# Layer 1: the rounded part of the modulated features is written by ScalarE from PSUM, not by GpSimd

### What does this kernel compute?

```python
h = _layernorm(x) * (1 + ca) + sa                  # per batch: columns "SA", "CA"
x = x + ga * attn(h, wq, wk, wv, wo)               # 32 heads of 16, rope, causal softmax
h = _layernorm(x) * (1 + cb) + sb                  # columns "SB", "CB"
x12 = h @ w12.T + b12; x1, x2 = split(x12)
x = x + gb * ((silu(x1) * x2) @ w3.T + b3)
```

### What was edited?

The high part is written by ScalarE with a second activation of the same PSUM tile, into the fp32r tile instead of `hf`, right behind the plain one. GpSimd keeps the subtraction only. One signal now tells of both writes, and the signal of the low part counts once for each of the four tiles. Both uses, the front's and the feed-forward part's, are changed.

```diff
@@ -141,7 +141,7 @@
         self.bn_done, self.var_ready = S("bn_done", TT), S("var_ready", 1)
         self.ve_ready, self.rs_ready = S("ve_ready", 1), S("rs_ready", 1)
         self.xn_ready, self.lnT_ps = S("xn_ready", 1), S("lnT_ps", 1)
-        self.hf_ready, self.h_ready = S("hf_ready", KT), S("h_ready", 2 * KT)
+        self.hf_ready, self.h_ready = S("hf_ready", KT), S("h_ready", KT)
         self.qk_ps, self.raw_ready = S("qk_ps", 2 * KT), S("raw_ready", KT)
         self.sin_ready, self.cos_ready = S("sin_ready", KT), S("cos_ready", KT)
         self.rp_ready, self.rph_ready, self.rpl_ready = S("rp_ready", KT), S("rph_ready", KT), S("rpl_ready", KT)
@@ -186,12 +186,19 @@
                                  ).then_inc(fr.half_in[i].sem, 16)
 
 
-def high_and_low(pool, fr, high, low_, need, ready, b):
+def features(act, fr, high, col, shift, scale, ready):
+
+    for k in range(KT):
+        for out_ in (fr.hf, high):
+            ins = act.activation(out_[:, k], fr.tpT[:, k], ACT.Identity, bias=col[:, shift * KT + k:shift * KT + k + 1],
+                                 scale=col[:, scale * KT + k:scale * KT + k + 1])
+        ins.then_inc(ready.sem, 1)
+
+
+def remainder(pool, fr, high, low_, need, ready, b):
 
     for k in range(KT):
         wait(pool, need, b, k + 1)
-        pool.tensor_tensor(high[:, k], fr.hf[:, k], fr.one[:].broadcast_to([P, T]), ALU.mult).then_inc(ready.sem, 1)
-        wait(pool, ready, b, 2 * k + 1)
         pool.tensor_tensor(low_[:, k], fr.hf[:, k], high[:, k].bitcast(F32), ALU.subtract).then_inc(ready.sem, 1)
 
 
@@ -203,7 +210,7 @@
         wait(pool, fr.ve_ready, b, 1)
         pool.tensor_tensor(fr.rs[:], fr.ve[:], fr.mhalf[:], ALU.pow).then_inc(fr.rs_ready.sem, 1)
     elif step == "features":
-        high_and_low(pool, fr, fr.hh, fr.hl, fr.hf_ready, fr.h_ready, b)
+        remainder(pool, fr, fr.hh, fr.hl, fr.hf_ready, fr.h_ready, b)
     elif step == "sin":
         s = i % 2
         wait(pool, fr.sin_ready, b, i + 1)
@@ -221,9 +228,7 @@
         wait(act, fr.colA_in, b, 16)
         wait(act, fr.lnT_ps, b, 1)
         before(act, fr.v_ps, b, TT)
-        for k in range(KT):
-            act.activation(fr.hf[:, k], fr.tpT[:, k], ACT.Identity, bias=fr.colA[:, SA * KT + k:SA * KT + k + 1],
-                           scale=fr.colA[:, CA * KT + k:CA * KT + k + 1]).then_inc(fr.hf_ready.sem, 1)
+        features(act, fr, fr.hh, fr.colA, SA, CA, fr.hf_ready)
     elif step == "qk" and i % 2 == 1:
         c, s = i // 2, i // 2 % 2
         if c >= 2:
@@ -314,7 +319,7 @@
             wait(pe, fr.raw_ready, b, i // 2 - 1)
         for k in range(KT):
             if i == 0:
-                wait(pe, fr.h_ready, b, 2 * k + 2)
+                wait(pe, fr.h_ready, b, k + 1)
             c, a = 2 * w + k // 2, k % 2 * D + m * P
             ins = split3(pe, fr.pv[:, i // 2 % 2, i % 2 * T:(i % 2 + 1) * T], fr.high[c][:, a:a + P],
                          fr.low[c][:, a:a + P], fr.hh[:, k], fr.hl[:, k], k == 0, k == KT - 1)
@@ -1148,7 +1153,7 @@
         att_ready = S("att_ready", 2 * KT)
         ath_ready, atl_ready = S("ath_ready", KT), S("atl_ready", KT)
         o_ps, x1_ready, x1b_ready = S("o_ps", 1), S("x1_ready", 1), S("x1b_ready", 1)
-        h2f_ready, h2_ready = S("h2f_ready", KT), S("h2_ready", 2 * KT)
+        h2f_ready, h2_ready = S("h2f_ready", KT), S("h2_ready", KT)
         g_ps, sg_ready, fh_ready = S("g_ps", KT), S("sg_ready", KT), S("fh_ready", KT)
         fhh_ready, fhl_ready, fdown = S("fhh_ready", KT), S("fhl_ready", KT), S("fdown", KT)
         of_ready, xo_ready = S("of_ready", 1), S("xo_ready", 1)
@@ -1313,7 +1318,7 @@
                 if step in FRONT:
                     front_gpsimd(pool, front, step, b, i)
                 elif step == "h2":
-                    high_and_low(pool, front, h2h, h2l, h2f_ready, h2_ready, b)
+                    remainder(pool, front, h2h, h2l, h2f_ready, h2_ready, b)
                 elif step == "weights" and i == W1A - 1:
                     pool.wait_ge(w1_low.sem, W1A)
                     pool.memset(V[:, :, :, HD:2 * HD], 0.0).then_inc(set_up.sem, 1)
@@ -1341,12 +1346,6 @@
             act.copy(identb[:], ident[:]).then_inc(set_up.sem, 1)
             act.copy(maskb[:], mask[:]).then_inc(set_up.sem, 1)
             act.wait_ge(set_up.sem, 5)
-
-            def modulated(col, s, c, ready):
-                for k in range(KT):
-                    act.activation(hf[:, k], tpT[:, k], ACT.Identity,
-                                   bias=col[:, s * KT + k:s * KT + k + 1],
-                                   scale=col[:, c * KT + k:c * KT + k + 1]).then_inc(ready.sem, 1)
 
             def inner_high(b, i):
                 if i >= 2:
@@ -1391,8 +1390,8 @@
                     wait(act, lnT_ps, b, 1)
                     if not last(b):
                         last_ = isinstance(b, int) and b == NB - 2
-                        wait(act, h_ready, b + (1 if last_ else 2), 2 * KT)
-                    modulated(colB, SB, CB, h2f_ready)
+                        wait(act, h_ready, b + (1 if last_ else 2), KT)
+                    features(act, front, h2h, colB, SB, CB, h2f_ready)
                 elif step == "inner":
                     s = i % 2
                     wait(act, g_ps, b, i + 1)
@@ -1622,7 +1621,7 @@
                     for g in range(2):
                         for k in range(KT):
                             if i == 0 and g == 0:
-                                wait(pe, h2_ready, b, 2 * k + 2)
+                                wait(pe, h2_ready, b, k + 1)
                             a = w12col(k) + g * D + i * P
                             ins = split3(pe, bank[:, i, g * T:(g + 1) * T], wh_of(a, P), wl_of(a, P),
                                          h2h[:, k], h2l[:, k], k == 0, k == KT - 1)
```

### What does the profiler show before the change?

How to read it: one execution, slowest core, us unless ns; L and a number is a source line. 1 busy time by engine, 2 the same in 40 slices (tenths; PEclk the granted TensorE clock), 3 DMA queues, 4 the chain that set the end, 5 groups by cost and what they waited for, 6 DMA issues and landing times. The chain is left out here.

```text
span 1678.3 us, 23850 instructions
## 1 busy us (share of the span) xinstructions
PE 1363.6 (81%) x9154; PEld 1020.3 (61%) x9154; DVE 1137.9 (68%) x1036; ACT 719.4 (43%) x1483; POOL 271.7 (16%) x301
## 2 busy tenths in 40 slices
PE   5617689797979798898958178898999999999896
PEld 1215466676757576666746155767677777676665
DVE  4539999999999999999744254545454545453432
ACT  2276465656665655655331133242424242424141
POOL 0000000101010100001030021323232323232112
PEclk9758789999999999899989587999999999999797
DMA  9431111121121121211201627151616152525110
GB/s 376 152 143 51 63 70 64 46 82 50 51 83 62 63 82 63 82 51 45 100 20 57 128 82 128 58 128 45 131 51 133 51 127 56 123 48 122 26 41 19
DMA packets 61881, 140.72 MB, mean 84 GB/s; under 512 B 14400, under 2 KB 32192, under 8 KB 53632
## 3 DMA queue, kind: packets, MB, share of 16 engines
q1 hardware_dynamic: 61824, 139.94, 28.7%
HBM read 113.69 MB, written 25.69 MB: 83 GB/s over the span
## 5 line engine op out<-in xcount | busy, mean ns | idle before, releaser
L939 DVE TENSOR_TENSOR_SCAN l_early<-l_early 128x2048 f32<-128x2048 f32 x64 | 282.8, 4419 | 10.3 <-ACT l_early L782 9.4
L992 PE MATMUL pv<-l_early,fr_ident 128*128 128x256 f32 x1024 | 243.5, 393 | 29.7 <-DVE l_early L945 29.7
L1008 PE MATMUL gu<-l_h2h,w 128*128 128x256 f32 (+1 forms) x704 | 202.2, 321 | 66.4 <-POOL l_h2l L759 33.6
L992 PEld LDWEIGHTS pv<-l_early,fr_ident 128*128 128x128 f32 x1024 | 199.8, 197 | 75.7 <-DVE l_early L945 35.4
L782 ACT ACTIVATE l_early<-l_early,l_A 128x255 f32<-128x255 f32 x512 | 210.5, 500 | 33.4 <-DVE l_early L925 31.5
L1008 PEld LDWEIGHTS gu<-l_h2h,w 128*128 128x128 f32 (+1 forms) x704 | 145.9, 207 | 82.4 <-DVE l_hh L962 39.8
L1008 PE MATMUL gu<-l_h2l,w 128*128 128x256 f32 (+1 forms) x704 | 187.6, 300 | 0.0
L1018 PE MATMUL op<-w,l_hh 128*128 128x512 f32 (+1 forms) x352 | 170.3, 612 | 8.5 <-DVE l_hh L962 8.5
L1425 DVE TENSOR_REDUCE l_nm<-l_bank 128x6 f32<-128x768 f32 x128 | 118.2, 953 | 75.7 <-PE l_bank L1518 74.8
L911 DVE TENSOR_TENSOR l_early<-l_early,shared 128x2048 f32<-128x2048 f32 x64 | 160.0, 2500 | 0.0
L1008 PEld LDWEIGHTS gu<-l_h2l,w 128*128 128x128 f32 (+1 forms) x704 | 146.5, 208 | 4.1 <-issue 3.6
(11 more groups left out here) (188 smaller groups left out, 2707.3 us busy)
## 6 DMA issues: line engine op xcount, KB each, us to landing
shared<-s_bc SPq DMA_DIRECT2D x32, 1024.0 KB, 6.4
fr_late<-s_qk SPq DMA_DIRECT2D x192, 128.0 KB, 6.0
shared<-in_wmod SPq DMA_DIRECT2D x4, 2048.0 KB, 13.0
raw<-in_w SPq DMA_DIRECT2D x8, 1024.0 KB, 13.0
s_qk<-shared SPq DMA_DIRECT2D x32, 256.0 KB, 2.2
s_qk<-fr_rpl SPq DMA_DIRECT2D x32, 256.0 KB, 2.5
shared<-in_w SPq DMA_DIRECT2D x14, 512.0 KB, 4.8
shared<-s_rows SPq DMA_DIRECT2D x24, 256.0 KB, 4.0
```

The costliest lines, as they stand in the source:

```text
L939: dve.tensor_tensor_scan(ws, dA[:, i % DR].rearrange("p n t -> p (n t)"), ws, 0.0, ALU.mult, ALU.add).then_inc(scanned.sem, 1)
L992: ins = pe.matmul(ys[:, k], ident[:], w[:, s, n], start=False, stop=(h == HALF - 1 and k % 2 == 1 and n == NH - 1), skip_group_check=True)
L1008: ins = pe.matmul(gu[0:r, s, g, :], wk, hk, start=(k == 0 and part_ is h2h), stop=last)
```

### How long did it take before?

| | |
|---|---|
| time, median of 3 runs | 1682.19 us (1681.79 to 1689.19) |
| profiled execution: time, span | 1680.04 us, 1678.3 us |
| PE, share of the span busy | 81% |
| DVE | 68% |
| ACT | 43% |
| POOL | 16% |
| PE busy in 1155 to 1239 us, one batch of layer 1 | 77.16 of 84 us |
| ACT, POOL busy in the same stretch | 28.87, 26.81 us |

### Did it help?

Faster: a run takes 1.5% less time than it did.

| | before | after |
|---|---|---|
| median (lowest to highest) | 1684.04 us (1681.79 to 1689.19, 6 runs) | 1658.54 us (1652.43 to 1663.21, 6 runs) |
| ratio, 95% interval | | 0.9845, 0.982 to 0.9871 |
| profiled execution: time, span | 1680.04, 1678.3 us | 1652.43, 1650.6 us |
| mean granted clock of TensorE | 0.908 | 0.923 |

The kernel became 25.5 us faster by the medians.

The account below looks back on a forecast made before the run. The prediction took GpSimd's pairs ahead of the next batch's cosine product as the bound: 13 us from six batches, 1.5 from the tail and 2 from the clock, about 16 off 1682.2, giving 1666 us, range 1653 to 1677.

Parts of the forecast that it names:

- What bounds the stretch: After the previous batch's second normalization: GpSimd's four rounding-and-subtraction pairs delay the next batch's cosine product, holding VectorE's turn 4.62 us.
- GpSimd's step is 2.2 us shorter, 13 us in six batches: GpSimd's pairs after the second normalization: cosine product, turn, maxima and TensorE's restart come 2.2 us earlier, 13 us in all.
- Almost the whole 1.91 us wait should close, and part of the later one stays: TensorE's waits for VectorE's maxima: nearly all of the 1.91 us closes, part of the later 0.62 us stays.
- ScalarE's added work costs nothing: ScalarE's rounding of the rotated part slips about 2 us, but VectorE still subtracts before the turn: no cost.
- The way to a slower kernel, by this subtraction: VectorE's subtraction, delayed by ScalarE, precedes turn and maxima: a microsecond more in six batches, 1688 us; slower by over 0.5%: 0.03.
- GpSimd's four pairs for the first normalization's features (the front) give nothing: The front's own four pairs on GpSimd run ahead of their use, so shortening them gains nothing.
- which I count at a sixth, 2 us in all: TensorE's clock behind the idle time: some work may run at 2.4 GHz, up to 2 us a batch, counted at a sixth.
- The last batch's tail, 1.5 us: Last batch's tail, with no other work to fill in: shorter GpSimd pairs give some 1.5 us, an estimate.

### Why was the prediction right, and which term was too small?

The main cause: GpSimd's step for the second normalization's features stood ahead of the next batch's cosine product, on which VectorE's turn (it joins the rotated halves) and its maxima and then TensorE waited. With four of its eight operations gone that product ends 2 us earlier in six batches; TensorE's idle time shrinks from between 2.5 and 3.2 us to 1.3 us, and in five of the six batches of the profiled execution the clock no longer falls to 1.2 GHz behind it. The time went from 1684.04 to 1658.54 us. The stretch in question is counted from the power, GpSimd's short operation of the second normalization, to the first silu of the feed-forward part. The forecast was 1666 us, with 1653 to 1677 as its range: right in direction and inside the range, but with a gain of 16 us where 25.5 were measured.

- **What bounds the stretch: right.** The forecast put the cost on GpSimd's order, not on its load (14 to 16% busy). With GpSimd's order alone changed, the cosine product ahead of the untouched four pairs, the stretch from power to first silu shrank by 20.7 us over six batches and the kernel took 1671.25 us, against 1681.78. With GpSimd's multiplications put back into the changed kernel the time was 1682.05 us, against 1678.79 for the kernel before in the same comparison.
- **GpSimd's step is 2.2 us shorter, 13 us in six batches: right within a tenth.** The first matmul of the feed-forward part came 1.98 us earlier behind the power (15.56 against 17.54 us), so 12 us. Eight activations were put at 3.9 us and took 3.75, and the cosine product started 2.42 us earlier. It ended only 1.96 us earlier, since it took 1.74 us in place of 1.28; it now runs beside VectorE's subtraction (1234.58 to 1235.38).
- **"Almost the whole 1.91 us wait should close, and part of the later one stays": right for the first.** That wait is gone. The later one stays whole, at 1.32 us, where it was 0.62 to 1.33 us before, shortest where the clock had fallen ahead of it.
- **ScalarE's added work costs nothing: right.** Its rounding slipped, VectorE's subtraction started 1.8 us later behind the power (at 1234.58 us), and the turn at 1236.57 still waited 1.19 us for GpSimd alone. The way to a slower kernel, by this subtraction, did not occur.
- **GpSimd's four pairs for the first normalization's features (the front) give nothing: right as far as shown.** With only these changed the kernel took 1684.41 us against 1681.78, ratio 1.0008 (0.9991 to 1.0025). With only the feed-forward ones changed it took 1663.32 us (0.9876, 0.9847 to 0.9905), and this interval overlaps that of the full change, so a small share of the front's on top of the other is not excluded.
- **The clock, "which I count at a sixth, 2 us in all": the step that failed.** The forecast took up to 2 us a batch for a clock that does not fall, and a chance of a sixth. The price was about right (1.5 to 2.2 us), the chance was not. In the two profiled executions the stretch to the first silu differs by 21.6 us, 12 of them the shorter wait, and the other 9.6 us go with the clock: it fell in six of six batches before and in one of six after. That it follows the idle time was shown by filling the first wait with useless matmuls in the kernel before: 1676.16 us against 1681.78, ratio 0.9955 (0.9928 to 0.9983), with the clock held in four of six batches of the execution that was profiled, the fastest of eight. The profile before had both things beside each other, 1.9 and then 0.6 to 1.3 us of idle time and a clock of 0.50 to 0.66 behind it in every batch; with the longer of the two waits forecast to vanish, a sixth was too low.
- **The last batch's tail, 1.5 us: too small.** From its power to the end of the span it gained 3.4 us. With only the feed-forward features changed it gained 2.4, and 1.0 with GpSimd's order alone changed, which leaves the tail as it was, so up to 1 us of it may not be the change's. TensorE waited for each of GpSimd's pairs there, and now waits once. These are the lines of TensorE's timeline with such a wait, first before, then after:

```profile
1649.50 0.55 PE L286 MATMUL l_bank<-w 128*128 128x256 f32 x1 [2.24 <-POOL w L195]
1650.79 0.58 PE L286 MATMUL l_bank<-w 128*128 128x256 f32 x1 [0.31 <-POOL w L195]
1652.16 0.58 PE L286 MATMUL l_bank<-w 128*128 128x256 f32 x1 [0.36 <-POOL w L195]
1653.54 0.58 PE L286 MATMUL l_bank<-w 128*128 128x256 f32 x1 [0.36 <-POOL w L195]
```

```profile
1624.97 0.55 PE L291 MATMUL l_bank<-w 128*128 128x256 f32 x1 [2.00 <-POOL w L202]
```

The four waits sum to 3.27 us before and the one left is 2.00. The power to the first silu took 13.64 us there before and 11.10 after, 2.54 us less, so 1.3 of them are waits; the rest goes with the clock, which came back to 2.4 GHz sooner (the window from 12 us behind the power has a granted clock of 0.68 before and 1.00 after).

The 12, 9.6 and 3.4 us make up 25 of the 27.7 us by which the two profiled spans differ; that the rest belongs to the change is not shown.

What stays open is the spread of the changed kernel's executions over 11 us. Its trace shows two things that can vary: one batch lost 1.5 us to a fallen clock with the same 1.3 us of idle time ahead as in the five others, and TensorE waited between 0 and 2.1 us at the head of a batch's attention for q and k from HBM, and up to 3.7 us in other kernels' traces. How much each has in the other executions was not measured.

### What carries over to other kernels?

An engine that is busy for 16% of the time can set the pace where its in-order list puts a long step of one chain ahead of a short step of another; look for the wait behind that short step, and try the order as well as the length. Price a pause of TensorE with the granted clock behind it: here the wait alone was worth 2 us a batch and the clock behind it another 1.5 to 2.2. But moving a step can shift the wait to its next consumer: with the cosine product taken first the kernel gained 10.5 us, where shortening the step gained 25.5, and 6 us of the shortfall were a later wait of 2.4 us with the clock behind it. Before a difference of medians is put down to an edit, compare the stretches that the edit does not touch: in that same trace 10 us more went to late transfers of q and k.

### What did the runs show of the hardware?

A fall of TensorE's clock is not a fixed consequence of a pause. It goes with how much idle time there is, but not strictly. With 1.8 to 2.3 and then 0.4 to 1.3 us of idle time it fell in all 18 batches of three kernels. With 1.3 us alone, ahead of the same matmuls, the granted clock stayed at 1.00 in five batches of the changed kernel and fell in the fifth of the six; with only the feed-forward features changed it fell in two of six. With 0.2 and 1.3 us, the first wait being filled with matmuls, it stayed in four batches and fell in two. With 0.7 to 0.8 us, when GpSimd took the cosine product first, it stayed in all six, and fell behind a later wait of 2.4 us in four of them. The Trainium skill, "TensorE: Matmul & The Clock Gate", section "What's actually happening", states that the count of slow matmuls at a kernel's start varies from run to run of one kernel. No run here looks at that start; what these traces show is a variation between batches of one execution.

GpSimd and VectorE slow each other when both work from SBUF. VectorE's two 128x256 turns took 0.41 to 0.43 us with GpSimd idle, and 0.83 and 0.95 us beside GpSimd's rounding and subtraction; GpSimd's cosine product took 1.74 us in place of 1.28 beside VectorE's subtraction. VectorE's maxima, which read PSUM, took 0.95 to 0.96 us beside GpSimd's rounding as well as without. The Trainium skill, "GPSIMD Engine Reference", section "Specifications", says that the SBUF interfaces are shared with VectorE and that there is contention with VectorE instructions that have two inputs in SBUF; by that rule, the traces agree.
